# Attention in units of 256 queries, with two steps of scores and sums put together

## The edit

A unit has 256 queries in place of 512, and a step has two blocks of 128 keys in place of one, so a unit has 16 steps and there are 64 units. The exponential still has 1,024 columns: two heads, two key blocks, 256 queries. A step has four score matmuls and four sum matmuls of 256 columns. The sums of both heads of the pair lie in one PSUM bank, and there is one such bank in place of three; there are three score buffers in place of two. The loop goes by two steps: scores of two steps, exponentials of two, sums of two, then two pieces of side work.

```diff
-        sc = [... for i in range(2)]
-        pv = [... for i in range(3)]
+        sc = [... for i in range(3)]
+        pv = ps2.enter_context(nc.psum_tensor("pv", [128, 512], F32))
...
-        steps = [(hf, pi, kc) for hf in range(2) for pi in range(16) for kc in range(32)]
+        steps = [(hf, pi, qs, k2) for hf in range(2) for pi in range(16) for qs in range(2) for k2 in range(16)]
...
-            if s >= 2:
-                p.wait("tensor", t_e[s - 2])
+            if s >= 3:
+                p.wait("tensor", t_e[s - 3])
...
-            for r in range(2):
-                t_s[s] = p.mm(sc[s % 2][:, r * 512:(r + 1) * 512],
-                              KT[64 * r:64 * r + 64, pp * 4096 + kc * 128: pp * 4096 + kc * 128 + 128],
-                              q_[64 * r:64 * r + 64, j * 512:(j + 1) * 512],
-                              True, True, sig=(r == 1))
+            for c in range(2):
+                for r in range(2):
+                    k0 = pp * 4096 + (2 * k2 + c) * 128
+                    t_s[s] = p.mm(sc[s % 3][:, r * 512 + c * 256:r * 512 + c * 256 + 256],
+                                  KT[64 * r:64 * r + 64, k0:k0 + 128],
+                                  q_[64 * r:64 * r + 64, j * 512 + qs * 256:j * 512 + qs * 256 + 256],
+                                  True, True, sig=(c == 1 and r == 1))
...
+            if k2 == 0:
+                p.wait("tensor", pv_free[0])
+            for c in range(2):
+                for r in range(2):
+                    o = (2 * k2 + c) * 768 + pp * 192 + 64 * r
...
+                        pv[:, r * 256:(r + 1) * 256], VT[:, o:o + 128],
+                        ex[s % NE][:, r * 512 + c * 256:r * 512 + c * 256 + 256],
+                        start=first and r == 0, stop=last, skip_group_check=True),
...
-            t_a = p.v(lambda e: e.tensor_copy(nsA[:], pv[bA][:]))
-            t_b = p.v(lambda e: e.tensor_copy(nsB[:], pv[bB][:]))
+            t_a = p.v(lambda e: e.tensor_copy(nsA[:], pv[:]))
+            pv_free[0] = t_a
...
-            vec[0] = max(vec[0], now[0]) + 7.5
+            vec[0] = max(vec[0], now[0]) + 4.2
...
-        s_mm(0)
-        s_mm(1)
+        for s in range(3):
+            s_mm(s)
         s_exp(0)
-        for s in range(NS):
-            now[0] = s
-            s_mm(s + 2)
-            if s + 1 < NS:
-                s_exp(s + 1)
-            s_pv(s)
-            if s % 32 == 31:
-                s_norm(s)
+        s_exp(1)
+        for g in range(0, NS, 2):
+            now[0] = g
+            s_mm(g + 3)
+            s_mm(g + 4)
+            s_exp(g + 2)
+            s_exp(g + 3)
+            s_pv(g)
+            s_pv(g + 1)
+            if g % 16 == 14:
+                s_norm(g + 1)
+            step()
+            now[0] = g + 1
             step()
```

More of the change, by code:

```diff
@@ L156, in build_nc @@
         nsA = at("nsA", Z + 192, 512, F32)
-        nsB = at("nsB", Z + 194, 512, F32)
-        den = at("den", Z + 196, 512, F32)
+        den = at("den", Z + 196, 256, F32)
         rpF = [at(f"rpF{i}", Z + 198 + 2 * i, 512, F32) for i in range(2)]
@@ L464, in build_nc @@
         ps2 = stack.enter_context(ExitStack())
-        sc = [ps2.enter_context(nc.psum_tensor(f"sc{i}", [128, 1024], F32)) for i in range(2)]
-        pv = [ps2.enter_context(nc.psum_tensor(f"pv{i}", [128, 512], F32)) for i in range(3)]
+        sc = [ps2.enter_context(nc.psum_tensor(f"sc{i}", [128, 1024], F32)) for i in range(3)]
+        pv = ps2.enter_context(nc.psum_tensor("pv", [128, 512], F32))
         fP = ps2.enter_context(nc.psum_tensor("fP", [128, 512], F32))
         fT = fP.ap().bitcast(BF16)
-        steps = [(hf, pi, kc) for hf in range(2) for pi in range(16) for kc in range(32)]
+        steps = [(hf, pi, qs, k2) for hf in range(2) for pi in range(16) for qs in range(2) for k2 in range(16)]
         NS = len(steps)
@@ L474, in build_nc @@
         t_pv = [None] * NS
-        pv_free = [None] * 3
+        pv_free = [None]
         qt_used = {}
@@ L482, in s_mm @@
                 return
-            hf, pi, kc = steps[s]
+            hf, pi, qs, k2 = steps[s]
             pp, j = pi // 4, pi % 4
-            if kc == 0 and j == 0:
+            if k2 == 0 and qs == 0 and j == 0:
                 for t in range(4 * hf, 4 * hf + 4):
                     p.wait("tensor", t_qt[pp, t])
-            if s >= 2:
-                p.wait("tensor", t_e[s - 2])
+            if s >= 3:
+                p.wait("tensor", t_e[s - 3])
             q_ = QTa[pp % 2] if hf == 0 else QTb[pp]
-            for r in range(2):
-                t_s[s] = p.mm(sc[s % 2][:, r * 512:(r + 1) * 512],
-                              KT[64 * r:64 * r + 64, pp * 4096 + kc * 128: pp * 4096 + kc * 128 + 128],
-                              q_[64 * r:64 * r + 64, j * 512:(j + 1) * 512],
-                              True, True, sig=(r == 1))
+            for c in range(2):
[5 more added lines that the diff above has]
+                                  True, True, sig=(c == 1 and r == 1))
@@ L496, in s_mm @@
             qt_used[hf, pp] = t_s[s]
         def s_exp(s):
+            if s >= NS:
+                return
             p.wait("scalar", t_s[s], t_eb, t_pv[s - NE] if s >= NE else None)
-            t_e[s] = p.s(lambda e: e.activation(ex[s % NE][:], sc[s % 2][:], AF.Exp,
+            t_e[s] = p.s(lambda e: e.activation(ex[s % NE][:], sc[s % 3][:], AF.Exp,
                                                 bias=ebias[:], scale=0.125))
         def s_pv(s):
-            hf, pi, kc = steps[s]
+            hf, pi, qs, k2 = steps[s]
@@ L505, in s_pv @@
             pp = pi // 4
-            u = s // 32
             p.wait("tensor", t_e[s], t_ones, t_ones2)
[L508 to L514, removed]
+            if k2 == 0:
+                p.wait("tensor", pv_free[0])
@@ new lines, in s_pv @@
+            for c in range(2):
+                for r in range(2):
+                    o = (2 * k2 + c) * 768 + pp * 192 + 64 * r
+                    first = k2 == 0 and c == 0
+                    last = k2 == 15 and c == 1
+                    t_pv[s] = p.do("tensor", lambda e, o=o, r=r, c=c, first=first, last=last: e.matmul(
+                        pv[:, r * 256:(r + 1) * 256], VT[:, o:o + 128],
+                        ex[s % NE][:, r * 512 + c * 256:r * 512 + c * 256 + 256],
+                        start=first and r == 0, stop=last, skip_group_check=True),
+                        "t" if c == 1 and r == 1 else None)
@@ L519, in s_norm @@
         def s_norm(s):
-            hf, pi, kc = steps[s]
-            u = s // 32
-            bA, bB = (2 * u) % 3, (2 * u + 1) % 3
+            hf, pi, qs, k2 = steps[s]
             p.wait("vector", t_pv[s], ns_free[0])
-            t_a = p.v(lambda e: e.tensor_copy(nsA[:], pv[bA][:]))
-            t_b = p.v(lambda e: e.tensor_copy(nsB[:], pv[bB][:]))
-            pv_free[bA], pv_free[bB] = t_a, t_b
+            t_a = p.v(lambda e: e.tensor_copy(nsA[:], pv[:]))
+            pv_free[0] = t_a
             p.wait("vector", t_a)
-            p.v(lambda e: e.tensor_copy(den[0:64, :], nsA[64:128, :]))
-            p.wait("vector", t_b)
-            t_d = p.v(lambda e: e.tensor_copy(den[64:128, :], nsB[0:64, :]))
+            p.v(lambda e: e.tensor_copy(den[0:64, :], nsA[64:128, 0:256]))
+            t_d = p.v(lambda e: e.tensor_copy(den[64:128, :], nsA[0:64, 256:512]))
             p.wait("vector", t_d)
@@ L533, in s_norm @@
             p.wait("vector", t_r)
-            lo = pi * 512
-            p.v(lambda e: e.tensor_tensor(aoT[hf][0:64, lo:lo + 512], nsA[0:64, :], den[0:64, :], ALU.mult))
+            lo = pi * 512 + qs * 256
+            p.v(lambda e: e.tensor_tensor(aoT[hf][0:64, lo:lo + 256], nsA[0:64, 0:256], den[0:64, :], ALU.mult))
             ns_free[0] = p.v(lambda e: e.tensor_tensor(
-                aoT[hf][64:128, lo:lo + 512], nsB[64:128, :], den[64:128, :], ALU.mult))
+                aoT[hf][64:128, lo:lo + 256], nsA[64:128, 256:512], den[64:128, :], ALU.mult))
             t_ao[hf, pi] = ns_free[0]
-            vec[0] = max(vec[0], now[0]) + 7.5
+            vec[0] = max(vec[0], now[0]) + 4.2
         def vec_busy(us):
```

## What the kernel has to compute

```python
h = x + layernorm(attn(layernorm(x)))
# attn: q = xn @ wq (32 heads of 64), k = xn @ wk, v = xn @ wv (8 heads of 64), rope on q and k,
#       softmax(q k^T / 8) v, four query heads share one key head, then @ wo
y = h + layernorm(ffn(layernorm(h)))
# ffn: relu((xn2 @ sign(up)^T) * up_scale) @ sign(down)^T * down_scale * output_scale, hidden 8192
```

## The kernel as it stood

| | |
|---|---|
| time, median of 3 (us) | 2432.42 (2430.66 to 2563.12) |
| the profiled execution's time; its span (us) | 2430.39; 2428.8 |
| PE, ACT, DVE busy in the span (us) | 2295.6, 1530.5, 798.1 |
| first score matmul begins (us) | 348.39 |
| last exponential ends (us) | 1430.75 |
| 700 to 780 us: PE, ACT, DVE busy (us of 80) | 78.93, 79.63, 20.94 |
| granted TensorE clock, 700 to 780 us | 1.00 |
| exponential on ScalarE: count, mean of one | 1024, 1128 ns |

### Its profile

One profiled execution on the slowest core, in us unless ns is written; L12 is line 12 of the kernel. 1 busy time (PEld: TensorE's weight loads), 2 busy tenths in 40 slices (PEclk: granted clock), 3 DMA queues, 4 the chain that ended last, 5 costly groups with the idle time before them and its releaser, 6 DMA issues.

```text
span 2428.8 us, 29968 instructions; the slowest of 8 cores (2422.3 to 2428.8 us)
## 1 busy us (share of the span) xinstructions
PE 2295.6 (95%) x11136; PEld 882.5 (36%) x11136; DVE 798.1 (33%) x1165; ACT 1530.5 (63%) x1477; POOL 81.3 (3%) x89
## 2 busy tenths in 40 slices
PE   2999999999999999999999998899999999999995
PEld 1544542222222222222222233344444444444442
DVE  4556633233332233223422444212121122112256
ACT  4635669999999999999999964322223222232224
POOL 0000000000000000000000000000000000000006
PEclk9999999999999999999999999999999999999997
DMA  8422422200000020423325644644334443344553
GB/s 248 145 91 92 146 59 47 35 1 1 1 1 1 4 32 1 74 40 62 78 48 92 119 132 146 217 171 159 139 139 156 171 159 139 139 154 169 175 196 139
DMA packets 45532, 249.98 MB, mean 103 GB/s; under 512 B 9424, under 2 KB 9424, under 8 KB 21200
## 3 DMA queue, kind: packets, MB, share of 16 engines
q1 hardware_dynamic: 34272, 211.96, 24.8%
q0 software_dynamic: 9936, 35.69, 9.2%
q10 hardware_dynamic: 1184, 0.43, 0.1%
HBM read 266.96 MB, written 16.78 MB: 117 GB/s over the span
## 4 chain that ended last, share of the span: by engine, by line
PE 82%; ACT 7%; issue 4%; DVE 4%; DMA 2%; POOL 1%; POOLq 0%; DVEq 0%; SPq 0%; ACTq 0%
PE woP L62 35%; PE pv L62 20%; PE sc L62 12%; PE fP L62 5%; ACT ex L500 4%; PE vP L62 4%; PE kP L62 3%; PE qP L62 1%; DMA wstg<-wk 1%; PE tpP L66 1%; DVE bst L257 1%; POOL dacc L988 1%; DVE nsA L524 0%; DMA sf_sb<-dns 0%; ACT dacc L985 0%
## 5 line engine op out<-in xcount | busy, mean ns | idle before, releaser
L500 ACT ACTIVATE ex<-sc,ebias 128x1024 bf16<-128x1024 f32 x1024 | 1065.9, 1128 | 9.5 <-PE sc L62 4.7
L62 PE MATMUL pv<-ex,VT 128*128 128x512 bf16 x2048 | 626.1, 385 | 6.0 <-DVE nsA L524 4.5
L784 ACT ACTIVATE pan<-stg 128x2048 bf16<-128x2048 f32 x128 | 234.3, 1897 | 614.4 <-PE woP L62 602.1
L62 PE MATMUL woP<-xn2Tb,pan 128*128 128x512 bf16 x1024 | 233.1, 381 | 7.9 <-DVE hidb L929 6.5
L62 PE MATMUL woP<-xn2Ta,pan 128*128 128x512 bf16 x1024 | 234.1, 382 | 6.6 <-DVE hida L929 5.5
L62 PE MATMUL woP<-pan,hidb 128*128 128x512 bf16 x1024 | 223.6, 379 | 0.0
L62 PE MATMUL woP<-pan,hida 128*128 128x512 bf16 x1024 | 223.6, 379 | 0.0
L62 PE MATMUL sc<-QTb,KT 64*128 64x512 bf16 x1024 | 200.1, 385 | 16.7 <-ACT ex L500 8.3
L62 PEld LDWEIGHTS pv<-ex,VT 128*128 128x128 bf16 x2048 | 119.1, 97 | 246.9 <-issue 246.9
L62 PE MATMUL sc<-QTa,KT 64*128 64x512 bf16 x1024 | 200.3, 386 | 8.8 <-ACT ex L500 1.1
L62 PEld LDWEIGHTS woP<-xn2Ta,pan 128*128 128x128 bf16 x1024 | 100.8, 99 | 129.7 <-issue 11.0
(11 more groups left out here) (103 smaller groups left out, 1729.1 us busy)
## 6 DMA issues: line engine op xcount, KB each, us to landing
stg<-upw SPq DMA_DIRECT2D x64, 1024.0 KB, 8.5
stg<-dnw SPq DMA_DIRECT2D x64, 1024.0 KB, 8.4
xb<-x SPq DMA_DIRECT2D x32, 1024.0 KB, 5.6
wo<-wo POOLq DMA_DIRECT2D x48, 512.0 KB, 6.4
out<-dacc SPq DMA_DIRECT2D x16, 512.0 KB, 2.7
wqA<-wq POOLq DMA_DIRECT2D x12, 512.0 KB, 11.8
wstg<-wk SPq DMA_DIRECT2D x4, 1024.0 KB, 19.7
wstg<-wv SPq DMA_DIRECT2D x4, 1024.0 KB, 17.0
```

The costliest lines, as they stand in the source:

```text
L62: return self.do("tensor", lambda e: e.matmul(out, lhsT, rhs, start=start, stop=stop), "t" if sig else None)
L500: t_e[s] = p.s(lambda e: e.activation(ex[s % NE][:], sc[s % 2][:], AF.Exp, bias=ebias[:], scale=0.125))
L784: t_sign[n, k] = p.s(lambda e: e.activation(pan[n % 2][:, k * 2048:(k + 1) * 2048], stg[sl][:], AF.Sign))
```

## Measured

Run time went down by 1.7%.

| | before | after |
|---|---|---|
| time, median (us) | 2441.94 over 4 runs; 2431.51 over 7 later runs | 2393.84 |
| ratio after to before, 95% interval | | 0.9833 [0.9804, 0.9862] |
| core 0: start of the first and of the last exponential (us) | 348.9, 1429.6 | 349.9, 1391.2 |
| between the two (us) | 1080.7 | 1041.3 |

The kernel became 1.7% faster. In some executions the cores of one half of the chip ran at a lower mean granted clock than the others (0.87 against 0.99 in one of them); they are left out of the ratios here and of the times in the sixth experiment, but not of the medians. Against the later, closer runs of before it is 2431.51 - 2393.84 = 37.7 us; on core 0 attention is 39.4 us shorter.

The account below looks back on a forecast made before the run. ScalarE's exponentials were taken to bound attention: 1029 us plus about 12 makes 1041, 41 us less than 1082.4; with 2 us taken off that gain for the sum bank's copy, the forecast was 2393 us, range 2381 to 2425.

Parts of the forecast that it names:

- ScalarE's floor: In attention, ScalarE's exponentials set the pace after the change: 1,024 x 1.005 = 1029 us.
- some 12 us beside them: In attention, about 12 us for the start and the layer norms' small ScalarE instructions, giving 1041 us.
- the copy of the sums: At unit ends, the single sum bank must be copied out before the next unit; 2 us taken off the gain.
- The forecast had 1.96: TensorE's need for two attention steps with two side matmuls: 1.96 us, under the 2.02 of two exponentials.
- about 0.2 us goes from every two steps: In attention on TensorE, two steps share one pair of changes between half-height and full-height matmuls, saving some 0.2 us.
- Matmuls of half the width: In attention, twice as many matmuls of half the width cost little: weight loads hide and the halves overlap.
- the strongest way to the other side: Half-width score matmuls no longer overlap: 0.88 instead of 0.44 us in two steps, about 2515 us; slower by over 2%: 0.07.
- softening the wait for the single sum bank: At unit ends, three score buffers let ScalarE go on during the bank's copy, for which 2 us is taken off.

Follow-up runs that it names:

- the sixth experiment: The kernel after, with each exponential from the fifth on over 896 of its 1,024 columns: 2333.34 and 2327.60 us.

## Review

### Why the prediction was right, and where its reckoning was short

**The size.** The forecast was 2393 us, made of one sum: attention falls from 1082.4 us to ScalarE's floor of 1,024 exponentials every 1.005 us, and some 12 us beside them, 1041 in all; 2 us are taken off the gain for the copy of the sums. The measured time was 2393.84 us. Attention in the profiled execution ran from 353.21 us, the first score matmul, to 1394.83 us, the last exponential: 1041.6 us, where 1041 was forecast, with the exponentials busy for 1029.8 us of it. The sum needs only that TensorE stays under ScalarE's floor, by whatever means; so the number bears out the floor, and not the forecast's account of how TensorE gets under it, which was incomplete (below).

**The main cause.** Before, the usual step with a side matmul was set by TensorE, at 1.08 us, and the usual step without one by ScalarE, at 1.005 us (medians). The change takes TensorE's need under ScalarE's in pairs of steps with two side matmuls as in those without any, and ScalarE's exponentials then set the pace of both: 2.01 us for two steps with side work and without. When 128 of 1,024 columns were left out of each exponential, the kernel fell to 2327.6 and 2333.3 us and TensorE, with two side matmuls in a pair, to 1.95 us: under the 2.01 of two exponentials, but only just. The forecast had 1.96.

**Shared changes of height.** The scores use half of TensorE's rows for each matmul, the sums and side matmuls all of them. The step of the forecast that about 0.2 us goes from every two steps, because the scores of two steps stand together and share their changes between half and full height, was right. With one side matmul put back between the two steps' scores, and nothing else changed, a pair of steps took 2.17 us of TensorE; with the same matmul put one place further, among the full-height ones, 2.02, and with both side matmuls behind the sums and shorter exponentials, so that ScalarE did not hold TensorE back, 1.95. So two further changes cost 0.22 us, 0.11 each. The Trainium skill's page "TensorEngine Tiling (Array Packing)" says under Key Properties that changing the tiling mode drains TensorE. The runs show the price of a change, which fits that; the drain itself no run shows. What the trace shows is that the weights of the first matmul behind a change are loaded 0.004 us ahead of it, where they are loaded 0.107 us ahead if the height stays: the price is about that of a weight load (0.10 us) that stands open. In the whole kernel that one place of a side matmul was worth 2415.69 - 2394.82 = 20.9 us.

**Matmuls of half the width.** That they cost little was right: 256 columns take 0.11 us where 512 take 0.22, and the two row halves still overlap, so the strongest way to the other side (score matmuls of half the width no longer running in both row halves at once, about 2515 us) did not come. The Trainium skill's page "TensorE: Matmul & The Clock Gate" has, under Back-to-back issue gap, 262 cycles as the isolated gap for 256 columns, an estimate of 0.109 us at 2.4 GHz, and the trace agrees. That section of the Trainium skill also gives 131 ns for matmuls of 512 columns in a stream; it is not seen here, where they follow one another every 0.22 us, and the measurement decides.

**What the forecast left out.** It put the whole gain down to shared changes and gave the third score buffer only the part of softening the wait for the single sum bank. The runs divide it otherwise. With three buffers and units of 256 queries, but with as many changes as before in a pair with two side matmuls, the kernel took 2415.7 us: 15.8 of the whole gain of 37.7 us were there already. The rest, 21.9 us, came with the shared changes. The reason for the first part is room to run ahead: with two buffers two steps without side work take 2.01 us, the length of their exponentials; with three they took 1.78 us in that run, because TensorE, late from steps with side work, could catch up, and the exponentials went on every 1.00 us meanwhile, nine in a row in the stretch that was read. The loop by pairs is not needed for that: with three buffers and one step at a time, where no change is shared, two steps without side work took 1.73 us and two with side work 2.17. And the two parts need each other: pairs of steps in the kernel with two buffers took 2478.7 us, 47 us more than before, since ScalarE waited for scores that stood behind a whole pair's sums and side matmuls. A reader who had taken the forecast's account and made only the loop go by two steps would have lost 2%.

**The single sum bank.** The next unit's sums must wait until VectorE has copied the one bank of sums. The forecast took 2 us off the gain for that, and the profile shows 4.2 us of waits there: few, as forecast, since two steps' scores and side matmuls stand ahead of the wait. With one step at a time those waits were 35.7 us, and the kernel took 2442.0 us, more than before, in spite of the third buffer. With the first two steps of each unit put together and the others alone, 18.2 us were left and it took 2419.2 us.

**What stays open.** Units of 256 queries were not tried by themselves: in this kernel they are what frees the PSUM room for the third buffer, and no run has the one without the other. A run with short units and two buffers would have told them apart. The 15.8 us are thus those of the buffer, the shorter unit and the loop by pairs together, though the shortened steps without side work point to the buffer.

### What to carry to other kernels

Where two engines feed each other through buffers, and one is the slower in some steps and the other in the rest, look at the steps of each kind apart: the sum of the slower ones is what is paid, and one more buffer lets the steps with room pay for those without. Put matmuls of the same height together, in groups as long as the buffers allow, and add the buffer before the grouping: grouping makes the other engine wait longer for its next input. Then put side work among the matmuls of its own height.

### What was not expected of the hardware

The mean length of an exponential in the profile rose from 1128 to 1514 ns while the spacing of their starts, where ScalarE sets the pace, was the same, 1.005 us: when its input is ready well ahead of time, the record of an instruction begins long before the one in front of it has ended (in the kernel after mostly 0.4 to 0.7 us before, in the kernel before some 0.1), so its length tells nothing of the engine's rate. The spacing, or the count over the busy time (1029.8 us for 1,024), does. And a change between half-height and full-height matmuls costs about 0.1 us with both widths that ran here: 0.11 us among groups of 256 columns, and about the same in the kernel before (0.32 us from the scores of 512 columns to the sums, where the matmuls themselves need 0.22).
